# Linear attention with a routed network: the plan of the units moved ahead of the last attention rows, and two weight sets prepared between the units

**Profiler page.** How to read it: one execution, slowest core, us unless ns; L and a number is a source line. 1 busy time by engine, 2 the same in 40 slices (tenths; PEclk the granted TensorE clock), 3 DMA queues, 4 the chain that set the end, 5 groups by cost and what they waited for, 6 DMA issues and landing times.

```text
span 851.8 us, 19760 instructions
## 1 busy us (share of the span) xinstructions
PE 728.2 (85%) x5264; PEld 672.9 (79%) x5264; DVE 699.2 (82%) x2390; ACT 565.1 (66%) x1142; POOL 576.1 (68%) x581
## 2 busy tenths in 40 slices
PE   4999999999999999999955888887878888788730
PEld 3899999999999999999954877777778777778730
DVE  5989999999999999999994888787777787788730
ACT  4866677776778766786613777676667676677620
POOL 1056667666677666776765777777777777777771
PEclk9999999999999999999985999999999999999975
DMA  6245544556545544433337999999999999999999
GB/s 177 69 153 205 202 145 175 192 186 211 174 146 203 179 159 141 144 126 111 119 119 255 320 342 322 319 340 321 348 313 330 333 338 324 328 335 341 336 308 306
DMA packets 142316, 202.15 MB, mean 237 GB/s; under 512 B 16176, under 2 KB 117184, under 8 KB 142208
## 3 DMA queue, kind: packets, MB, share of 16 engines
q1 hardware_dynamic: 114144, 116.47, 43.8%
q0 software_dynamic: 28064, 84.43, 25.8%
HBM read 104.19 MB, written 105.04 MB: 246 GB/s over the span
## 4 chain that ended last, share of the span: by engine, by line
PE 53%; DMA 24%; POOL 6%; issue 5%; DVE 5%; SPq 3%; ACT 1%; POOLq 0%; DVEq 0%; ACTq 0%
PE bank_a L321 24%; DMA rows_by_expert<-xn,f_id 12%; PE bank_x L321 12%; PE bank_y L321 11%; DMA x_in<-rows_by_expert 7%; POOL rows_by_expert L577 6%; DMA xn<-rows_by_expert 4%; PE bank_a L1449 2%; PE bank_a L1293 2%; SPq L439 1%; SPq L328 1%; PE bank_x L1352 1%; DMA xn<-in_L_attn_bo_dram 1%; DMA up_last<-in_L_ffn_expert_up_dram 0%; PE bank_a L1411 0%
## 5 line engine op out<-in xcount | busy, mean ns | idle before, releaser
L577 POOL DMA_INDIRECT rows_by_expert<-xn,f_id x286 | 277.7, 971 | 95.4 <-issue 57.0
L493 POOL DMA_INDIRECT rows_by_expert<-xn,slots_now x192 | 193.9, 1010 | 112.0 <-issue 45.6
L1248 DVE TENSOR_TENSOR xt_l<-bank_a,xt_h 128x512 fp32r<-128x512 f32 x143 | 98.8, 691 | 59.5 <-ACT xt_h L701 57.6
L701 ACT CAST xt_h<-bank_a 128x512 fp32r<-128x512 f32 x143 | 83.9, 587 | 89.9 <-PE bank_a L1449 85.8
L321 PE MATMUL bank_y<-ws,hs_h 128*128 128x256 f32 x512 | 94.4, 282 | 1.4 <-DVE hs_l L1000 1.4
L321 PE MATMUL bank_x<-xt_h,ws 128*128 128x512 f32 x256 | 92.2, 402 | 0.0
L499 POOL DMA_INDIRECT rows_by_expert<-xn,slots_now x64 | 79.8, 1247 | 17.9 <-issue 14.2
L321 PEld LDWEIGHTS bank_y<-ws,hs_h 128*128 128x128 f32 x512 | 81.0, 188 | 4.3 <-DVE hs_l L1000 1.6
L1449 PE MATMUL bank_a<-ident,xn 128*128 128x128 f32 x288 | 48.3, 292 | 34.2 <-DMA xn<-rows_by_expert 33.5
L1449 PE MATMUL bank_a<-ident,x_in 128*128 128x128 f32 x284 | 46.2, 285 | 31.5 <-DMA x_in<-rows_by_expert 30.5
L321 PE MATMUL bank_y<-ws,hs_l 128*128 128x256 f32 x256 | 72.5, 283 | 0.0
(11 more groups left out here) (299 smaller groups left out, 2452.9 us busy)
## 6 DMA issues: line engine op xcount, KB each, us to landing
xn<-rows_by_expert SPq DMA_DIRECT2D x215, 272.0 KB, 5.2
x_in<-rows_by_expert SPq DMA_DIRECT2D x71, 272.0 KB
rows_by_expert<-spare SPq DMA_DIRECT2D x22, 544.0 KB, 5.5
x_in<-in_L_attn_x_dram SPq DMA_DIRECT2D x16, 512.0 KB, 3.9
out_dram<-rows_by_expert SPq DMA_DIRECT2D x8, 1024.0 KB, 14.4
rows_by_expert<-xn,f_id POOLq DMA_INDIRECT x286
rows_by_expert<-xn,slots_now POOLq DMA_INDIRECT x256
w_raw<-in_L_ffn_expert_up_dram SPq DMA_DIRECT2D x32, 64.0 KB
```

Source lines behind the costliest of these rows:

```text
L493: G.indirect_dma_start(out=half_rows[:, :], in_=xn[:, c % NB, s, 0:RW], in_offset=None, out_offset=bass.IndirectOffsetOnAxis(ap=slots_now[ ...
L577: G.indirect_dma_start(out=half_rows[:, :], in_=f_y[u % YB][:, tile], in_offset=None, out_offset=bass.IndirectOffsetOnAxis(ap=f_id[:, u % ...
L701: S_.copy(f_h[u % 4], A[u % 2][:, :].rearrange("p (c s t) -> p c s t", c=KD, s=2)).then_inc(fx_hi, 1)
L1248: V.tensor_tensor(f_l[u % 4], A[u % 2][:, :].rearrange("p (c s t) -> p c s t", c=KD, s=2), f_h[u % 4].bitcast(F32), ALU.subtract).then_inc ...
```

**Old kernel.**

| What | Value |
| --- | --- |
| Time, median of 3 runs | 856.61 us (856.32 to 857.12) |
| Profiled execution, its own time | 853.91 us |
| Profiled execution, span | 851.8 us |
| PE busy | 728.2 us (85%) |
| PEld busy | 672.9 us (79%) |
| DVE busy | 699.2 us (82%) |
| ACT busy | 565.1 us (66%) |
| POOL busy | 576.1 us (68%) |
| Mean granted TensorE clock, share of full speed | 0.966 |

**Reference program.**

```python
def reference(x, Wq, bq, Wk, bk, Wv, bv, Wo, bo, gate_weight, expert_up, expert_down, shared_up, shared_down):
    # x: (16, 512, 256) float32; 16 experts, inner size 128; shared network 256 -> 512 -> 256
    xn = layernorm(x)                                    # eps 1e-05, no scale or shift
    # linear attention
    Q = elu(xn @ Wq.T + bq) + 1.0
    K = elu(xn @ Wk.T + bk) + 1.0
    V = xn @ Wv.T + bv
    KV = einsum('bnd,bne->bde', K, V)
    Z = einsum('bnd,bd->bn', Q, K.sum(axis=1) + 1e-06)
    attn = (einsum('bnd,bde->bne', Q, KV) / Z[..., None]) @ Wo.T + bo
    # routed network: 4 groups of 4 experts, the best 2 groups, the best 4 experts in them
    t = xn.reshape(-1, 256)
    scores = sigmoid(t @ gate_weight.T)
    group_scores = top_k(scores.reshape(T, 4, 4), 2)[0].sum(-1)
    masked = where(expert_in(top_k(group_scores, 2)), scores, 0.0)
    idx = top_k(masked, 4)[1]
    w = take(scores, idx); w = w / (w.sum(-1) + 1e-20) * 2.5
    combine = zeros(T, 16).at[:, idx].add(w)
    up = einsum('th,ehi->eti', t, expert_up)
    down = einsum('eti,eih->eth', silu(up), expert_down)
    moe = einsum('te,eth->th', combine, down)
    shared = silu(t @ shared_up) @ shared_down
    return x + attn + (moe + shared).reshape(B, S, H)
```

**Change tried.** The plan is made without waiting for the attention rows of the last batch and for the end of the shared network: in the last batch VectorE does the routing first, then `count_units`, `plan_units` and `plan_rows`, and after `plan_ready` the attention rows and the shared sum. TensorE does the down products of the last batch's first two slices and the up products of its last two behind the attention products, and the last two down products behind the turning of the plan, whose result goes to another bank. SyncE waits for the attention rows only ahead of the fifth unit's rows. GpSimd's scatters of the batch before the last hang on other events, none of them a down product. Experts are now prepared in reverse order, and two sets, which only late units need, are loaded, shaped and split between the units (at units 3 to 6 and 12 to 20). The down product and the sum of unit 0 are done in the unit's own turn, and those of units 1 and 2 in the turns of units 2 and 4, instead of two turns later.

```diff
--- before.py
+++ after.py
@@ -260,6 +260,7 @@
...
         AB = 2
+        LAST_SET_LOADED = 12
         w2 = sb("w2", [P, WB, 2])
@@ -365,7 +366,7 @@
...
                 else:
-                    up, down = expert_up[i - SH], expert_down[i - SH]
+                    up, down = expert_up[SH + E - 1 - i], expert_down[SH + E - 1 - i]
                 for kd in range(KD):
@@ -408,19 +409,19 @@
...
 
-            load_set(SH + E - 1)
-            sp.wait_ge(plan_ready, 1)
             sp.wait_ge(zeros_stored, 16 * len(zero_rows))
-            sp.wait_ge(attn_ready, SUB * B)
             sp.wait_ge(scattered[(B - 3) % NB], scatters_until(B - 3))
...
                 sp.wait_ge(added[k], PRIMED)
+            sp.wait_ge(plan_ready, 1)
 
...
                 wait(sp, fu_done, u - RB + 3)
+                if u == 4:
+                    sp.wait_ge(attn_ready, SUB * B)
                 row_of[u] = four_from(mybir.EngineType.SP, 0, u, 0, SLOTS - UR)
@@ -439,6 +440,8 @@
...
             for u in range(UNITS + SUMS_BEHIND):
+                if u == LAST_SET_LOADED:
+                    load_set(SH + E - 1)
                 if u < UNITS:
@@ -537,30 +540,33 @@
...
                     scatter_first(last, 1)
-                    pool.wait_ge(down_done, SH * c + 1)
-                    scatter_first(last, 2)
-                    pool.wait_ge(up_done, SH * c + 3)
-                    scatter_first(last, 3)
-                    pool.wait_ge(down_done, SH * c + 2)
-                    scatter_row(last, 6)
                     if c + 1 < B:
+                        pool.wait_ge(down_done, SH * c + 1)
+                        scatter_first(last, 2)
+                        pool.wait_ge(up_done, SH * c + 3)
+                        scatter_first(last, 3)
+                        pool.wait_ge(down_done, SH * c + 2)
+                        scatter_row(last, 6)
                         pool.wait_ge(xt_done, c + 2)
-                    scatter_row(last, 7)
-                    pool.wait_ge(p_done, KD * (c + 1))
-                    scatter_row(last, 8)
-                    pool.wait_ge(c_done, SUB * c + 2)
-                    scatter_row(last, 9)
-            pool.wait_ge(c_done, SUB * B)
-            scatter_row(B - 2, 10)
-            pool.wait_ge(down_done, SH * B)
-            scatter_row(B - 2, 11)
+                        scatter_row(last, 7)
+                        pool.wait_ge(p_done, KD * (c + 1))
+                        scatter_row(last, 8)
+                        pool.wait_ge(c_done, SUB * c + 2)
+                        scatter_row(last, 9)
+            pool.wait_ge(rank_done, B)
+            scatter_first(B - 2, 2)
+            pool.wait_ge(p_done, KD * (B - 1) + 1)
+            scatter_first(B - 2, 3)
+            pool.wait_ge(p_done, KD * B)
+            scatter_row(B - 2, 6)
+            scatter_row(B - 2, 7)
+            for s in range(SUB):
+                pool.wait_ge(c_done, SUB * (B - 1) + s + 1)
+                scatter_row(B - 2, 8 + s)
             pool.wait_ge(route_ready, B)
-            scatter_row(B - 1, 0)
-            scatter_row(B - 1, 1)
-            for n in range(2, SUB * (TOP_K - 1)):
+            for n in range(SUB * (TOP_K - 1)):
                 scatter_row(B - 1, n)
             pool.wait_ge(y_summed, B)
-            pool.wait_ge(plan_turned, 1)
             for s in range(SUB):
@@ -610,7 +616,7 @@
...
                 act.wait_ge(set_shaped, i + 1)
-                dst = ws[:, i, 0] if i < SH else we[:, i - SH, 0]
+                dst = ws[:, i, 0] if i < SH else we[:, SH + E - 1 - i, 0]
                 S_.copy(dst, raw(i)[:, :]).then_inc(set_hi, 1)
@@ -681,19 +687,21 @@
...
                     normalise(c + 1)
-                silu(n + 2)
-                hidden_high(n + 2)
-                set_high(c + SH - 1)
                 if after:
+                    silu(n + 2)
+                    hidden_high(n + 2)
+                    set_high(c + SH - 1)
                     turned_high(c + 1)
...
                     split_rows(c + 1)
+                else:
+                    silu(n + 2)
+                    hidden_high(n + 2)
                 silu(n + 3)
                 hidden_high(n + 3)
-            set_high(SH + E - 1)
 
@@ -707,6 +715,8 @@
...
                     act.wait_ge(c_done, SUB * B)
+                    act.wait_ge(set_lo, SH + E - 2)
+                if u == 24:
                     act.wait_ge(set_lo, SH + E)
@@ -720,13 +730,17 @@
...
                 S_.activation(f_hid[u % 2], X[u % 2][:, 0:UR], ACT.Silu).then_inc(fs_done, 1)
-                if u + TA < UNITS:
+                if 0 < u and u + TA < UNITS:
                     rows_high(u + TA)
...
                 S_.copy(f_hh[u % 3], f_hid[u % 2]).then_inc(fh_hi, 1)
+                if u == 0:
+                    rows_high(TA)
                 if u + 2 < UNITS:
                     stage(u + 2)
+                if u in (4, 18):
+                    set_high(SH + E - 2 + (u == 18))
 
@@ -830,7 +844,7 @@
...
                 dve.wait_ge(set_hi, i + 1)
-                both = ws[:, i] if i < SH else we[:, i - SH]
+                both = ws[:, i] if i < SH else we[:, SH + E - 1 - i]
                 V.tensor_tensor(both[:, 1], raw(i)[:, :], both[:, 0].bitcast(F32), ALU.subtract
@@ -1175,25 +1189,21 @@
...
                 if not after:
-                    hidden_low(n)
                     route_group_scores()
...
                     route_experts()
-                    hidden_low(n + 1)
                     dve.wait_ge(m_hi, c + 1)
...
                     queries_split(c)
-                    set_shape(c + SH - 1)
-                    hidden_low(n + 2)
                     products_low(c)
                     route_chain(c)
+                    hidden_low(n)
+                    hidden_low(n + 1)
                     count_units()
-                    hidden_low(n + 3)
-                    attention_rows(c)
                     plan_units()
@@ -1221,19 +1231,19 @@
...
             plan_rows()
-            dve.wait_ge(attn_ready, SUB * B)
-            shared_sum(B - 1)
-            set_low(SH + E - 2)
+            hidden_low(SH * B - 2)
+            hidden_low(SH * B - 1)
             dve.wait_ge(plan_turned, 1)
-            V.tensor_copy(table, A[0][0:COLS, 0:UR].rearrange("p (j u) -> p j u", j=2))
-            plan(V.tensor_tensor(experts_f, A[1][0:1, 0:WORDS * PACK].rearrange("p (w k) -> p w k", k=PACK),
+            V.tensor_copy(table, X[0][0:COLS, 0:UR].rearrange("p (j u) -> p j u", j=2))
+            plan(V.tensor_tensor(experts_f, X[1][0:1, 0:WORDS * PACK].rearrange("p (w k) -> p w k", k=PACK),
                                  place[:, :].unsqueeze(1).to_broadcast([1, WORDS, PACK]), ALU.mult))
...
             V.tensor_copy(packed, packed_f).then_inc(plan_ready, 1)
-            set_shape(SH + E - 1)
-            set_low(SH + E - 1)
+            attention_rows(B - 1)
+            dve.wait_ge(attn_ready, SUB * B)
+            shared_sum(B - 1)
 
@@ -1264,14 +1274,23 @@
...
             for u in range(UNITS + DB):
-                if u + TA < UNITS:
+                if 0 < u and u + TA < UNITS:
                     rows_low(u + TA)
...
                                     ).then_inc(fh_lo, 1)
-                if u >= DB:
+                if u == 0:
+                    rows_low(TA)
+                    sum_up(0)
+                if u in (2, 4):
+                    sum_up(u // 2)
+                if u >= 5:
                     sum_up(u - DB)
+                if u in (3, 16):
+                    set_shape(SH + E - 2 + (u == 16))
+                if u in (6, 20):
+                    set_low(SH + E - 2 + (u == 20))
 
@@ -1393,14 +1412,14 @@
...
                 last.then_inc(m_done, 1)
-                down(n)
-                up(n + 2, par)
-                if not after:
+                if after:
+                    down(n)
+                    up(n + 2, par)
+                    down(n + 1)
+                    turn_batch(c + 1)
+                else:
                     pe.wait_ge(q_ready, KD * (c + 1))
                     rank_batch(c, A[0])
-                down(n + 1)
-                if after:
-                    turn_batch(c + 1)
                 pe.wait_ge(m_lo, c + 1)
@@ -1412,7 +1431,8 @@
...
                             for d in range(KD)], start=False).then_inc(p_done, 1)
-                up(n + 3, par)
+                if after:
+                    up(n + 3, par)
                 pe.wait_ge(p_lo, KD * (c + 1))
@@ -1429,17 +1449,21 @@
...
                     up(n + SH, (c + 1) % 2)
+                else:
+                    for i in range(2):
+                        down(n + i)
+                        up(n + 2 + i, par)
+
+            pe.wait_ge(plan_made, 1)
+            pe.wait_ge(silu_done, SH * B)
+            for j in range(2):
+                T_.matmul(X[0][0:COLS, j * P:(j + 1) * P], u_tab[:, j, :], ident[:, :],
+                          start=(j == 0), stop=True, skip_group_check=True)
```

(18 more changed lines are left out.)

**Effect.** Change in run time: -0.37%.

The changed kernel takes 853.75 us (median of 7 runs, 852.14 to 854.83) where the kernel before takes 857.12 us (median of 7 runs, 855.93 to 857.89). The ratio is 0.9963, 95% interval 0.9951 to 0.9975: 3.4 us faster, with 2.1 to 4.2 us inside the interval. The table has the two profiled executions; the one of before, 853.91 us, was faster than any of the seven above, so the spans show no difference.

The account below looks back on a forecast made before the run. The prediction took the second stage as bound by GpSimd's 286 unit scatters at 1.27 us each; starting this stream earlier, with unit 4's scatters some 5.3 us earlier, took 5.3 us off, giving 851.3 us, within 849.2 to 854.2 us.

Parts of the forecast that it names:

- about 4 us: Second stage's start: the table, ready at 451.6 us before, comes about 4 us earlier, with the plan ahead of the attention rows.
- the first rows are then in about 4 us earlier: Start of the units: with the table about 4 us earlier, the first rows are loaded about 4 us earlier too.
- the end moves with the moment at which GpSimd's stream of unit scatters gets going: Second stage: GpSimd's 286 unit scatters take 364.6 us, 1.27 us each, so the end follows the start of this stream.
- the landing of the last batch's scatters holds back the units: Start of the units: sums from the fifth unit on may be loaded only when the last batch's scatters have landed.
- 2.7 us forecast: GpSimd's last batch scatters, ended at 461.2 us before: they lose waits of some 2.7 us in all.
- the sum, in two of its terms: The total: 5.3 us off from the earlier start, giving 851.3 us, with the rhythm of the scatters left alone.
- unit 4's scatter to be 5.3 us earlier: Fifth unit on GpSimd: its scatters start some 5.3 us earlier than before, and the end moves as much.
- the 5.2 us of the load: Load of sums from the fifth unit on: followed by 5.2 us to landing and the sum.
- the changed order would leave the rhythm alone: Second stage: the other engines only keep up with GpSimd's 1.27 us per scatter, and the changed order should not alter that.
- 1 us each on VectorE and ScalarE: Two weight sets between the units: each set costs VectorE and ScalarE about 1 us each, where both have slack.
- near 462 us, 7.5 us earlier: First unit scatter: with unit 0's down product and sum at once, it could start near 462 us, 7.5 us earlier.

**Why the prediction was right in direction and range, and too large in its sum.**

The forecast was 851.3 us (849.2 to 854.2) and faster; measured were 853.75 us, 3.4 us faster by the medians (0.37% by the ratio) instead of 5.3 us. Times of events below are counted from the split of the queries in the batch before the last, called the common count.

**The main cause: the plan is ready 4.5 us earlier, because it no longer stands behind the attention rows.** By the common count the unit table was ready at 50.85 us before and at 46.31 us after; the forecast said about 4 us. With this part alone undone, the attention rows and the shared sum put back ahead of the table, the kernel took 860.16 us, 5.5 us more than with the whole change (854.64 us, in the form that all experiments share, with a mask on the values that SyncE waits for), and 3.5 us more than the kernel before. So without the early plan the rest of the change gains nothing.

The early plan may not be enough alone. In the kernel before, VectorE stood still for 3.97 us behind the plan for the load of the last weight set, and did its first work for a unit 8.1 us after the plan was ready; in the changed kernel, which loads that set later, it was 5.4 us. The forecast has "the first rows are then in about 4 us earlier" from the plan alone and doesn't have this wait; VectorE's first work for a unit was 7.2 us earlier by the common count. No run has the early plan with the set left where it was, so how the gain is shared between the two isn't shown.

**That the end moves with the moment at which GpSimd's stream of unit scatters gets going held, once "gets going" is read as running without holes.** From unit 12 to the last unit the stream took 333.25 us before and 333.23 us after. Nearly every scatter occupies GpSimd for 0.96 us and is followed by 0.30 us of issue, in both kernels. The DMA engines are as good as full there too (share 0.98 to 1.00 from 500 to 800 us), but they don't set this pace: scatters of the first stage come back to back at the same 0.96 and 0.30 us with a share of 0.48 (60 to 400 us), and behind a pause of 3.6 us put ahead of unit 71 the share fell to 0.82 while the pace stayed. The pause cost 5.0 us (2.7 us at least within the intervals), and from there to the last unit scatter no part of it was made up. So a hole in the middle of this stream is paid in full. The Trainium skill, "Perfetto Trace Analysis", section "DMA Instruction — SWDGE (GPSIMD)", says that for such a DMA the profiler's end is the moment when the last DSP has finished generating the descriptors, and not the end of the data's movement. The trace agrees: rows of 0.96 us stand for scatters that by the chain of waits landed 3.32 and 6.91 us after their start.

**That the landing of the last batch's scatters holds back the units held too, at a smaller rate.** The forecast had it hold the sums from the fifth unit on; in the trace it holds the eighth unit's rows and, behind them on SyncE's queue, the sums from the fourth unit on. The scatters ended 2.4 us earlier (2.7 us forecast), and the load of the eighth unit's rows was issued 1.7 us earlier. With one wait added that made these scatters 5.1 us later, that load came 1.8 us later and the kernel took 857.32 us, 2.7 us more. A scatter that is late by some microseconds lands quicker: 3.32 us after its start, where the last one of the changed kernel took 6.91 us. SyncE's latest load had been issued 4.5 us ahead of it in the first case (459.16 and 463.67 us) and 0.8 us ahead in the second (459.51 and 460.32 us); that the loads in flight are what slows it is read from this and was not tried by itself. One row speaks against it: by the same chain the changed kernel's scatter of 452.74 us landed 1.18 us after its start, close behind four loads. The Trainium skill, "DMA: Bandwidth & Descriptors", section "SWDGE vs HWDGE vs iDMA", says that each DMA engine has 16 internal queues, that software and hardware descriptors feed different ones, and that the engine goes round-robin between them; the 6.91 us close behind loads and the 3.32 us long behind them fit it, the 1.18 us do not.

**The step that failed is the sum, in two of its terms.** It took unit 4's scatter to be 5.3 us earlier, and everything behind it as much. The 5.3 us aren't worked out from the 2.7 us of the scatters and the 5.2 us of the load that stand beside them. Unit 4's first scatter was 4.1 us earlier (79.2 before, 75.1 after, by the common count). And that the changed order would leave the rhythm alone did not hold for the first eight units: unit 3 was still 4.3 us ahead and unit 7 only 2.6 us. Unit 12's rows, which TensorE turns ahead of the down product of unit 8, for which unit 7's scatter waits, were issued 1.1 us later than before (76.66 instead of 75.58), though everything around them was earlier. SyncE issued the four loads of the last weight set just ahead of them. SPq's timeline of the changed kernel has it:

```profile
475.98 0.37 SPq L440 DMA_DIRECT2D xn<-rows_by_expert  x1
476.99 0.93 SPq L371 DMA_DIRECT2D w_raw<-in_L_ffn_expert_up_dram  x2
477.96 0.67 SPq L372 DMA_DIRECT2D w_raw<-n_L_ffn_expert_down_dram  x1
478.67 0.49 SPq L373 DMA_DIRECT2D up_last<-in_L_ffn_expert_up_dram  x1
479.70 0.39 SPq L430 DMA_DIRECT2D x_in<-rows_by_expert  x1
```

That these loads make the hole there is shown: with them moved to unit 16 the hole moved to unit 12 (2.2 us), and with them gone or at unit 40 it was gone. The forecast priced the two sets as 1 us each on VectorE and ScalarE, "where both have slack", and put nothing for the queue of SyncE, where the four loads took from 476.99 to 479.16 us and pushed unit 12's rows back.

**That unit 0's scatter could start "near 462 us, 7.5 us earlier" met the number by luck and was of no use.** It started at 462.14 us, in an execution that was 2.4 us late; by the common count it was 10.0 us earlier. But 6.7 us of that came back as holes at units 1, 2 and 7. With the down products of units 0 to 2 back two turns behind their up products, the first scatter came only 0.8 us later, and the time was the same (854.09 us beside 856.09 us of before, ratio 0.9976; with the whole change in the same form also 0.9976).

**What stays open.** Whether the set's loads cost time. Without them unit 12's scatter was 2.4 us and the last unit scatter 1.7 us earlier in the profile, and a hole in the middle of the stream costs its length at least; yet the kernel took 854.27 us beside 856.28 us of before, ratio 0.9980 (0.9965 to 0.9996), where 0.994 to 0.996 was expected. With the loads at unit 40 it was 0.9975 (0.9961 to 0.9989). Two ratios of this kind are told apart at about 0.2% (1.7 us), so a gain of 1 to 1.5 us may hide in it, one of 2 us hardly. In the profiled execution without the loads the stretch from the first output store to the end took 36.2 us instead of 34.0 us; over the eleven profiled executions (before, after and the nine experiments) it lies between 33.7 and 36.2 us, and what sets it was not tried. From unit 7 to the last unit scatter the changed kernel is 2.6 us ahead, 2.7 us less than the 5.3 us of the forecast: 1.2 us of that are missing at unit 4, and 1.5 us are lost from there to unit 7. No run shows that undoing this loss gives the time back, and the profiles don't fix the gain closer: to the end of the span the difference is 1.8 us, the medians have 3.4 us (2.1 to 4.2), and in the form with the mask the whole change measured 2.0 us (ratio 0.9976, 0.9963 to 0.9989).

**What to carry to other kernels.**

Find the one stream that has no slack (here 286 scatters at 1.27 us each), and count a change by where that stream stands once it runs without holes, not by when its first piece starts: here 10.0 us at the first piece were 2.6 us at the eighth. Work moved into the start of such a stream has to be looked for on the queue that issues it too: here four loads there put the next unit's rows back and opened a hole, and the same loads at unit 40 opened none (what the hole costs in time stayed open). Any wait ahead of the moved work ties the stream to one more engine: with the plan late, SyncE stood still for 2.6 us ahead of these loads. When two profiled executions are compared, count from an instruction ahead of the change: here they differed by 2.4 us before the reordered batch began.

**What the runs showed of the hardware that was not expected.**

The time from the start of an indirect scatter to its landing differed twofold for the same scatter: 6.91 us where the latest load of SyncE had been issued 0.8 us ahead of it, 3.32 us where it came 4.5 us behind the latest load. The loads as the cause were not tried by themselves.

GpSimd's indirect scatters of 128 rows came at one pace, 0.96 us and 0.30 us of issue, at a DMA share of 0.48, of 0.82 and of 1.00.

The same scatter in the same place of a batch that the change doesn't reorder took 0.96 us in one execution and 2.00 us in another; behind it VectorE's wait for GpSimd's `rstd` was 1.44 us instead of 0.34 us, and the batch ran about 1 us later from there on. The rows are POOL's timeline before, and then after:

```profile
391.85 0.96 POOL L493 DMA_INDIRECT rows_by_expert<-xn,slots_now  x1 [1.62 <-issue]
```

```profile
393.25 2.00 POOL L496 DMA_INDIRECT rows_by_expert<-xn,slots_now  x1 [1.68 <-issue]
```
